# Layer 1's second batch is turned one slot later, and its q and k chunks follow one slot later

## The chip, the cores and the metric

One core of a Trainium2 chip. The metric is the device time of one launch in microseconds, the median of several timed runs. A profile of one further execution gives the trace.

## What is computed

Two transformer layers on x (2 batches of 512 tokens, 144 channels), both modulated by a conditioning vector. Layer 0 ends in a mixture of four experts (top two), layer 1 in a plain MLP. What matters here is the attention of layer 1:

```python
x = x + gate_a[:, None, :] * _attn(_modulate(_ln(x), shift_a, scale_a), w_qkv, b_qkv, w_proj, b_proj)

def _attn(x, w_qkv, b_qkv, w_proj, b_proj):
    qkv = (x @ w_qkv + b_qkv).reshape(b, n, 3, H, HD)      # H = 16 heads of HD = 9
    scores = jnp.einsum('bhnd,bhmd->bhnm', q, k) * HD ** (-0.5)
    attn = jax.nn.softmax(scores, axis=-1)
    out = jnp.einsum('bhnm,bhmd->bhnd', attn, v)
    return out.transpose(0, 2, 1, 3).reshape(b, n, d) @ w_proj + b_proj
```

## The kernel before, in words

The order of all work is one list of stages, written out by `schedule()`. Each engine walks the same list and issues its own part of each stage, so the list is every engine's program order; semaphores tie the engines together. Counters run over the list: scores and other results that VectorE reads rotate through 3 memory banks (S), those that ScalarE reads through 4 (T).

**Attention** runs in slots (g, k): group g of four heads (0 to 3 are batch 0, 4 to 7 batch 1) and key tile k of four. A slot does two things. For its four heads TensorE makes transposed scores into T banks (L1469), ScalarE takes their exponential (L1237), and one slot later TensorE multiplies them with V (L1280). For a head that is needed later, unit 4g+k+6, TensorE makes four score tiles into S banks (L1450) and VectorE takes the row maximum of each (L1058). Each score into an S bank needs the maximum of three scores before. After every second unit the maxima of a pair are split into two bf16 parts (L820, L824), transposed (L1479), copied by ScalarE (L1244) and written into the query tile by GpSimd's DMAs in layer 1 (L658).

**Side work of VectorE** is kept in a list `beside`; `advance()` does one step of it. Behind a maximum of a slot three steps are done in layer 1 up to unit 15; behind the first two maxima of an even unit the pair's split stands instead. `finish()` does all that is left.

**A turn** (`("turn", l, b, "a")`) makes VectorE finish the list (the layer norm of that batch, L741 to L790, and the split of its last 16 channels, L697 to L711), TensorE transpose the result (L1310 after L700, L1315 after L711) and ScalarE copy it out (L1157, L1159).

**A q/k chunk** (`("qkv", 1, 1, c, c + 1)`, c = 0, 1, 2) is three matmul passes of TensorE into one T bank (L1339, L1341), two copies by ScalarE (L1179, L1180), three split steps on VectorE put into `beside` (L836, L839, L842) and writes to memory by SyncE (L502 for c = 0 and 1, L506 for c = 2). Chunks 0 and 1 hold q and k, chunk 2 the last element of each head of both. The chunk 3 to 4 makes V (L1347, L1349, L1187).

**The loads of batch 1 of layer 1** stand behind slot (1,3) and (2,3) in the list (`PIECES_AT`), two pieces of four head pairs each. For each piece SyncE waits for all seven writes, then issues six loads of keys (L432) and six of queries (L441); GpSimd issues the other six queries (L441), behind its part of the pair of slot (1,2). In layer 1 SyncE has no wait on slots between, so it starts the first piece as soon as the writes are in. TensorE waits for the first piece ahead of the first score of unit 16, in slot (2,2).

The lists that the change touches are these:

```python
after[0, 1] = [("turn", l, 1, "a")]
after[0, 2] = [("qkv", l, 1, 0, 1)]
PIECES_AT = (((0, 3), (1, 3)), ((1, 3), (2, 3)))
```

Of the kernel before, what the change touches and what calls it, by code (L numbers as in the profile page):

```python
# [68 lines left out]
def schedule():  # L69

    s = [("heat", 30, 2), ("ada", 0, 0), ("ln", 0, 0), ("warm", 28), ("turn", 0, 0, "a"), ("ln", 0, 1),
         ("qkv", 0, 0, 0, QKV), ("ada", 0, 1), ("warm", 12), ("ada", 0, 2), ("warm", 10), ("turn", 0, 1, "a"),  # L80
         ("warm", 5), ("qkv", 0, 1, 0, QKV), ("warm", 14)]
    for u in range(UNIT_LEAD):
        s += [("max", 0, u)] + ([("ada", 1, u)] if u < 3 else [])
    for l in range(L):
        n0 = B * l


        after = {(4, 3): [("osplit", l, 0)], (5, 0): [("turn", l, 0, "a")], (6, 1): [("proj", l, 0), ("ln", l, 2)],
                 (7, 1): [("turn", l, 0, "b")]}
        if l == 0:  # L90
            after[7, 2] = [("gate", 0)]
        else:
            after[0, 1] = [("turn", l, 1, "a")]
            after[0, 2] = [("qkv", l, 1, 0, 1)]
            after[0, 3] = [("qkv", l, 1, 1, 2)]
            after[1, 0] = [("qkv", l, 1, 2, 3)]
            after[1, 2] = [("qkv", l, 1, 3, QKV)]
        for g in range(B * HG):
            for k in range(NT):
                s += [("slot", n0, g, k)] + after.get((g, k), [])  # L100
        s += [("tail", n0, 0), ("tail", n0, 1), ("tail", n0, 2), ("osplit", l, 1)]
        if l == 0:

            s += [("fc1", 0, 0, 0, CHH), ("turn", 0, 1, "a"), ("ybias", 0), ("fc2", 0, 0, 0, 2), ("proj", 0, 1), ("ln", 0, 3),
                  ("fc2", 0, 0, 2, NT), ("fc1", 0, 1, 0, CHH), ("turn", 0, 1, "b"), ("fc2", 0, 1, 0, 2),
                  ("gate", 1), ("fc2", 0, 1, 2, NT)]

            s += [("ln", 1, 0), ("fc1", 1, 0, 0, CHH - 1), ("turn", 1, 0, "a"), ("ybias", 1), ("fc1", 1, 0, CHH - 1, CHH),
                  ("qkv", 1, 0, 0, QKV), ("fc2", 1, 0, 0, NT), ("fc1", 1, 1, 0, 5), ("max", B, 0),
                  ("fc1", 1, 1, 5, 7), ("max", B, 1), ("fc1", 1, 1, 7, CHH)]  # L110

            for j in range(NT):
                s += [("max", B, 2 + j), ("fc2", 1, 1, j, j + 1)]
            s += [("ln", 1, 1)]
        else:
            s += [("mlp1", 0, 0, 0, 1), ("turn", 1, 1, "a"), ("proj", 1, 1), ("ln", 1, 3), ("mlp1", 0, 0, 1, CH1),
                  ("mlp2", 0), ("turn", 1, 1, "b"), ("mlp1", 1, 0, 0, CH1), ("mlp2", 1)]
    return s


SCHED = schedule()
LATE0, LATE1 = 10, 6
LATE_FROM = 8
# [1385 lines left out]
```

## Time and profile before

| | us |
|---|---|
| median of 3 timed runs | 409.8 (409.56 to 411.72) |
| profiled execution, its time | 403.91 |
| profiled execution, its span | 401.8 |
| TensorE busy | 347.7 (87% of the span) |
| VectorE busy | 296.9 (74%) |
| ScalarE busy | 215.2 (54%) |
| mean granted TensorE clock | 0.97 of full |

The span runs from the first to the last instruction of the program; 2.1 us of the execution lie around it. Layer 1's attention starts at 260.2 us. All times below are microseconds from the start of the span. A row of the timeline gives start, duration, engine, line, operation, written and read tiles, count, and in brackets the engine's idle time before it with what ended that.

### The profile page before, as it was taken

The numbers are of one execution on the slowest core, as the hardware profiler recorded it, in microseconds if no ns is written. First come the engines' busy times: TensorE is split into PE (matmuls) and PEld (weight loads), VectorE is DVE, ScalarE is ACT, GpSimd is POOL, SyncE is SP. The second block draws the span as 40 slices with busy tenths as digits, with TensorE's granted clock in tenths as the row PEclk, the third lists the DMA queues.
The fourth block names the chain that finished last, engine by engine and source line by source line (L and its number), as shares of the span: only waits on it lengthen the run. The fifth ranks groups of instructions, "written<-read, shape, count | busy, mean of one in ns | idle before, by whom it ended". The sixth has DMA issues, their size and how long they took to land.

```text
span 401.8 us, 6383 instructions
## 1 busy us (share of the span) xinstructions
PE 347.7 (87%) x2087; PEld 155.6 (39%) x2087; DVE 296.9 (74%) x845; ACT 215.2 (54%) x441; POOL 109.2 (27%) x202
## 2 busy tenths in 40 slices
PE   8788989888978987999999977839798898977996
PEld 5445331222222332676847625503132222322555
DVE  7971898999979756283598166796989998973733
ACT  2344137788858766316164230236778887787330
POOL 5409995887545000000000001111145221110000
PEclk9899987999989999999999999977999999999999
DMA  7034763355214000000002440000332000000001
GB/s 192 10 85 104 185 137 87 88 174 146 90 34 88 11 2 0 0 2 1 2 0 49 117 101 0 2 0 0 83 123 66 2 3 0 3 0 2 1 2 59
DMA packets 20492, 20.62 MB, mean 51 GB/s; under 512 B 6614, under 2 KB 17323, under 8 KB 20459
## 3 DMA queue, kind: packets, MB, share of 16 engines
q1 hardware_dynamic: 14366, 17.23, 15.9%
q0 software_dynamic: 4448, 2.14, 2.7%
q10 hardware_dynamic: 1644, 0.85, 0.8%
q8 instruction: 17, 0.28, 0.3%
q14 instruction: 17, 0.13, 0.1%
HBM read 15.84 MB, written 4.14 MB: 50 GB/s over the span
## 4 chain that ended last, share of the span: by engine, by line
PE 49%; DVE 39%; issue 4%; ACT 3%; DMA 2%; SPq 1%; DVEq 0%; ACTq 0%
DVE nmax L1058 22%; PE bank L1422 11%; PE bank L1406 8%; PE bank L1280 6%; PE bank L1450 5%; PE bank L1432 3%; PE bank L1487 2%; PE bank L1409 2%; DVE hN L790 2%; DVE hN L750 2%; PE bank L1373 1%; PE bank L1363 1%; PE bank L1329 1%; PE bank L1456 1%; PE bank L1310 1%
## 5 line engine op out<-in xcount | busy, mean ns | idle before, releaser
L1058 DVE TENSOR_REDUCE nmax<-bank 128x1 f32<-128x512 f32 x256 | 163.0, 682 | 29.6 <-PE bank L1450 28.8
L1237 ACT ACTIVATE prob<-bank 128x512 f32<-128x512 f32 x256 | 132.3, 604 | 35.9 <-PE bank L1469 28.4
L1450 PE MATMUL bank<-Ks,Qs 54*128 54x512 bf16 x256 | 84.6, 396 | 25.9 <-DVE nmax L1058 22.7
L1469 PE MATMUL bank<-Qs,Ks 56*128 56x512 bf16 x256 | 80.6, 396 | 2.4 <-DMA Qs<-mT 1.4
L1280 PE MATMUL bank<-prob,Va 128*32 128x512 f32 x512 | 71.3, 630 | 3.5 <-ACT prob L1237 2.6
L658 POOL DMA_DIRECT2D Qs<-mT x32 | 17.7, 555 | 201.0 <-ACT mT L1244 201.0
L1450 PEld LDWEIGHTS bank<-Ks,Qs 54*128 54x128 bf16 x256 | 19.6, 94 | 102.1 <-DVE nmax L1058 82.0
L1211 ACT ACTIVATE big<-bank 128x512 f32<-128x512 f32 (+1 forms) x46 | 27.5, 597 | 57.4 <-PE bank L1409 57.4
L1422 PE MATMUL bank<-w,big 128*128 128x144 f32 (+1 forms) x320 | 43.8, 303 | 2.2 <-DVE nmax L1058 2.2
L1422 PEld LDWEIGHTS bank<-w,big 128*128 128x128 f32 (+1 forms) x320 | 37.5, 189 | 7.6 <-DVE nmax L1058 2.8
L1406 PE MATMUL bank<-hTb,w 128*128 128x512 f32 x72 | 37.0, 595 | 0.0
L1020 DVE SCALAR_TENSOR_TENSOR y<-bank,cw,y 128x144 f32<-128x144 f32 x32 | 11.7, 367 | 29.0 <-PE bank L1422 28.8
L1469 PEld LDWEIGHTS bank<-Qs,Ks 56*128 56x128 bf16 x256 | 18.5, 94 | 10.1 <-ACT prob L1237 3.0
L1244 ACT ACTIVATE mT<-bank 16x128 bf16<-16x128 bf16 x32 | 8.5, 265 | 25.1 <-PE bank L1479 25.0
L1280 PEld LDWEIGHTS bank<-prob,Va 128*32 128x32 f32 x512 | 10.2, 109 | 21.2 <-issue 10.8
L1409 PE MATMUL bank<-hSb,wstk 99*128 99x512 bf16 (+1 forms) x46 | 17.5, 380 | 0.0
L1406 PEld LDWEIGHTS bank<-hTb,w 128*128 128x128 f32 x72 | 13.2, 190 | 10.9 <-ACT big L1211 7.7
L1432 PE MATMUL bank<-wfc,big 128*128 128x144 f32 (+1 forms) x80 | 13.1, 306 | 0.0
L750 DVE SCALAR_TENSOR_TENSOR hN<-x,mv,mod 128x144 f32<-128x144 f32 x32 | 11.5, 368 | 1.8 <-ACT mod L1138 0.8
L1310 PE MATMUL bank<-ident,hN 128*128 128x128 f32 x32 | 5.6, 302 | 8.1 <-DVE stN L700 8.1
L1084 DVE RECIPROCAL rec<-bank 128x16 f32<-128x16 f32 x16 | 4.1, 258 | 11.1 <-PE bank L1487 10.8
L1487 PE MATMUL bank<-ident,oT 128*128 128x128 f32 x64 | 10.5, 287 | 1.7 <-DVE oT L1078 1.7
(178 smaller groups left out, 449.9 us busy)
## 6 DMA issues: line engine op xcount, KB each, us to landing
qk_parts<-prob SPq DMA_DIRECT2D x8, 192.0 KB
mod<-modulation SPq DMA_DIRECT2D x5, 288.0 KB, 4.6
Ks<-qk_parts SPq DMA_DIRECT2D x12, 108.0 KB
Qs<-qk_parts SPq DMA_DIRECT2D x24, 54.0 KB
Qs<-qk_parts SPq DMA_DIRECT2D x36, 36.0 KB
w<-in_L_cond_w_dram SPq DMA_DIRECT2D x3, 432.0 KB, 4.0
w<-in_L_cond_w_dram SPq DMA_DIRECT2D x4, 288.0 KB, 2.9
qk_parts<-staged SPq DMA_DIRECT2D x4, 192.0 KB
```

The costliest lines, as they stand in the source:

```text
L750: ins = V.scalar_tensor_tensor(hN[:, k, :], x[:, b, k, :], mv[:, b, k, 0:1], mod[l][:, b, scale, :], ALU.subtract, ALU.mult)
L1058: V.tensor_reduce(nmax[:, half, q * NT + tile:q * NT + tile + 1], bank[:, :], AX.X, ALU.max, negate=True).then_inc(s_free, 1)
L1211: A.activation(hmid[0:rows, c, :], bank[0:rows, :], ACT.Gelu_apprx_tanh).then_inc(t_free, 1)
L1237: A.activation(probs[:, k % 2, j ^ 1, :], bank[:, :], ACT.Exp, scale=SCALE).then_inc(t_free, 1)
L1280: ins = M.matmul(O_BANK[OW * j:OW * (j + 1), :], Va[b][:, k, h0 + j, :], probs[:, k % 2, j, :], start=(k == 0), stop=(k == NT - 1), skip_g ...
L1406: M.matmul(bank[0:rows, :], w[:, lo:lo + rows], h[:, :], start=True, stop=False)
L1409: M.matmul(bank[0:rows, :], stacked(name, lo, lo + rows), s[:, :], start=False, stop=True)\
L1422: ins = M.matmul(bank[:, 0:C], hmid[r0:r1, c, at], w2[r0:r1, chunk * C:(chunk + 1) * C], start=(c == parts[0][0]), stop=(c == parts[-1][0]))
L1432: ins = M.matmul(bank[:, 0:C], hmid[0:rows, c, k * P:(k + 1) * P], wfc2[0:rows, c, :], start=(c == 0), stop=(c == CH1 - 1))
L1450: M.matmul(bank[:, :], Qs[b][rows, p, tile * P:(tile + 1) * P], Ks[b][rows, p, :], start=True, stop=True).then_inc(s_full, 1)
L1469: M.matmul(bank[:, :], Ks[b][rows, p, k * P:(k + 1) * P], Qs[b][rows, p, :], start=True, stop=True).then_inc(t_full, 1)
L1487: ins = M.transpose(bank[:, q * P:(q + 1) * P], oT[:, gn % 2, q * P:(q + 1) * P], ident[:, :])
```

## The change

In layer 1 the turn of batch 1 moves from behind slot (0,1) to behind slot (0,2), and each of the three q/k chunks moves one slot on: behind (0,3), (1,0) and (1,1). The chunk that makes V stays behind (1,2), and the loads stay behind (1,3) and (2,3).

```diff
         else:
-            after[0, 1] = [("turn", l, 1, "a")]
-            after[0, 2] = [("qkv", l, 1, 0, 1)]
-            after[0, 3] = [("qkv", l, 1, 1, 2)]
-            after[1, 0] = [("qkv", l, 1, 2, 3)]
+            after[0, 2] = [("turn", l, 1, "a")]
+            after[0, 3] = [("qkv", l, 1, 0, 1)]
+            after[1, 0] = [("qkv", l, 1, 1, 2)]
+            after[1, 1] = [("qkv", l, 1, 2, 3)]
             after[1, 2] = [("qkv", l, 1, 3, QKV)]
```

## Rows read from the trace of the kernel before

**Rows 1.** The page: chain that ended last by engine; costliest group.

```profile
PE 49%; DVE 39%; issue 4%; ACT 3%; DMA 2%; SPq 1%; DVEq 0%; ACTq 0%
...
L1058 DVE TENSOR_REDUCE nmax<-bank 128x1 f32<-128x512 f32 x256 | 163.0, 682 | 29.6 <-PE bank L1450 28.8
```

**Rows 2.** Windows: stretch, length, busy us (instructions) per engine, granted clock, DMA share, GB/s.

```profile
116.00:118.00 2.00, 2.00 (x12) 0.39 (x11) 1.46 (x4) 0.60 (x1) 0.00 (x0) 0.50 0.00 0
...
264.00:266.00 2.00, 0.79 (x8) 0.28 (x12) 1.90 (x11) 0.60 (x1) 0.27 (x1) 0.99 0.02 2
...
268.00:270.00 2.00, 0.00 (x0) 0.00 (x0) 1.89 (x8) 0.00 (x0) 0.00 (x0) 0.50 0.00 0
...
276.00:278.00 2.00, 2.00 (x14) 0.56 (x8) 0.47 (x1) 0.27 (x1) 0.57 (x2) 0.95 0.00 0
```

**Rows 3.** Timeline of VectorE from the last norm step to chunk 0's split.

```profile
272.31 0.22 DVE L711 TENSOR_TENSOR stN<-rest,stN 128x64 bf16<-128x64 f32 x1
...
273.83 0.69 DVE L1058 TENSOR_REDUCE nmax<-bank 128x1 f32<-128x512 f32 x1 [1.30 <-PE bank L1450]
...
275.19 1.28 DVE L1058 TENSOR_REDUCE nmax<-bank 128x1 f32<-128x512 f32 x2
...
278.37 0.69 DVE L1058 TENSOR_REDUCE nmax<-bank 128x1 f32<-128x512 f32 x1 [1.90 <-PE bank L1450]
...
279.25 0.69 DVE L836 TENSOR_TENSOR big<-big 128x512 f32<-128x512 f32 x1 [0.19 <-ACT big L1180]
```

**Rows 4.** Timeline of TensorE: the turn, slots (0,3) and (1,0), slot (2,2).

```profile
271.68 1.11 PE L1310 MATMUL bank<-ident,hN 128*128 128x128 f32 x4 [3.83 <-DVE stN L700]
...
279.12 0.39 PE L1450 MATMUL bank<-Ks,Qs 54*128 54x512 bf16 x1 [0.34 <-DVE nmax L1058]
...
281.86 0.39 PE L1450 MATMUL bank<-Ks,Qs 54*128 54x512 bf16 x1
...
302.97 0.39 PE L1450 MATMUL bank<-Ks,Qs 54*128 54x512 bf16 x1
...
304.46 1.06 PE L1280 MATMUL bank<-prob,Va 128*32 128x512 f32 x8
```

**Rows 5.** Timeline of VectorE around the V chunk of slot (1,2).

```profile
292.67 1.27 DVE L1058 TENSOR_REDUCE nmax<-bank 128x1 f32<-128x512 f32 x2
294.10 0.26 DVE L1084 RECIPROCAL rec<-bank 128x16 f32<-128x16 f32 x1 [0.16 <-PE bank L1487]
...
295.87 3.18 DVE L1058 TENSOR_REDUCE nmax<-bank 128x1 f32<-128x512 f32 x5 [1.17 <-PE bank L1450]
```

**Rows 6.** Timeline of TensorE in layer 0, slot (5,0) with its turn.

```profile
115.57 0.44 PE L1450 MATMUL bank<-Ks,Qs 54*128 54x512 bf16 x1 [1.87 <-DVE nmax L1058]
...
115.95 1.93 PE L1280 MATMUL bank<-prob,Va 128*32 128x512 f32 x8
...
119.32 0.39 PE L1450 MATMUL bank<-Ks,Qs 54*128 54x512 bf16 x1
```

**Rows 7.** Timeline of SyncE's queue: chunk 2's writes, keys, queries.

```profile
289.63 1.95 SPq L506 DMA_DIRECT2D qk_parts<-big  x3
293.12 2.08 SPq L432 DMA_DIRECT2D Ks<-qk_parts  x6
295.56 2.28 SPq L441 DMA_DIRECT2D Qs<-qk_parts  x6
```

**Rows 8.** GpSimd's six query loads of the first piece: time from issue to landing.

```profile
DMA to landing us min/median/max: 2.5/2.6/4.1
```

**Rows 9.** Timeline of VectorE in layer 0, behind that turn.

```profile
119.74 2.48 DVE L1058 TENSOR_REDUCE nmax<-bank 128x1 f32<-128x512 f32 x4 [2.28 <-PE bank L1450]
```

**Rows 10.** Timeline of GpSimd: its first query load.

```profile
295.24 0.56 POOL L441 DMA_DIRECT2D Qs<-qk_parts  x1
```

**Rows 11.** DMA issues of 255 to 320: count, KB of each, time to landing.

```profile
Qs<-qk_parts POOLq DMA_DIRECT2D x12, 36.0 KB, 2.3
```

**Rows 12.** Windows: columns as in the second group, while both queues load.

```profile
294.00:298.00 4.00, 3.59 (x31) 1.66 (x31) 2.69 (x6) 2.86 (x6) 3.67 (x8) 1.00 0.48 145
```

## The prediction

> **What bounds the kernel now.** I read the page first. Its chain of work that ended last gives TensorE 49% and VectorE 39%, and the largest single piece of it is the row maximum of the scores, 682 ns each [rows 1]. So the attention stages are paced by VectorE's 128 row maxima per layer (four to a slot), and time is won or lost there where VectorE stands idle or does other work between two maxima. Then I went to the stretch that the change touches, the start of layer 1's attention, first by windows, then by the timelines of VectorE and TensorE, last by SyncE's own queue, because the moved stages end in transfers.
>
> In the windows TensorE is thin on work from 262 us (0.79 of 2 us at 264 to 266), does nothing from 268 to 270, and its granted clock stands at 0.50 (1.2 GHz) there; it is back at 0.95 on the mean of 276 to 278 [rows 2]. On VectorE [rows 3] the layer norm of batch 1 is done step by step between the maxima of slots (0,0) and (0,1). What is left of it runs bare, up to 272.53, because the turn makes VectorE finish the list. TensorE meanwhile waits 3.83 us for it [rows 4]: the turn stands ahead of slot (0,2) in its order, so it can't make the next scores. The bill comes to VectorE next: 1.30 us idle before 273.83, 1.90 before 278.37 (TensorE does the probabilities times V, a transpose and the q chunk at the low clock first), 0.19 before 279.25 [rows 3]. Until 293.9 VectorE is then full; at the V chunk of slot (1,2) it loses 0.16 and 1.17 more [rows 5]. Together 4.72 us of idle.
>
> **What the change moves, part by part.** Nothing is added or removed: the same instructions stand one slot further on, the turn behind (0,2), chunks 0, 1 and 2 behind (0,3), (1,0) and (1,1). The V chunk stays behind (1,2).
>
> *The turn.* The side list holds 22 steps at the start of slot (0,0) (3 for the last tile of layer 0, 19 of norm and split). Slots take three steps behind each maximum that has no pair split beside it: 6, 12, 6. In before 18 are covered by slots (0,0) and (0,1) and 4 run bare; now these 4 (L700 to L711) lie behind the third and fourth maxima of (0,2). That saves VectorE no work, only about 0.1 us of gaps between dependent steps, which I set at nothing. VectorE goes straight on at 271.4 with the four maxima of (0,2), whose first three scores TensorE can now make as banks come free. In before these four took 273.83 to 276.47, 2.64 us; with the 1.0 us of steps VectorE is through at about 275.0.
>
> TensorE's fourth score of (0,2) needs the bank of the first, so it comes at about 272.05. Behind it stand the probabilities times V, a pair transpose, eight transposes of the turn, and then the first score of (0,3). The same sequence at the same low clock stands once in layer 0: from 115.57 to 119.32, 3.75 us [rows 6]. So that score comes at 275.8, its maximum some 0.5 later, 276.3: VectorE is idle for 1.3 us, in place of the first 1.30. The stall is moved, not removed. Its four maxima take 2.5 us, to 278.8. The q chunk now stands behind (0,3): from the fourth score of a slot to the first of the next with a chunk between took 2.74 us (279.12 to 281.86) [rows 4], so from 277.0 to 279.75, with its maximum at 280.2. That is 1.4 us idle, in place of 1.90 and 0.19.
>
> *The chunks.* Their matmuls, ScalarE copies and VectorE splits are the same. From slot (1,0) on VectorE has a split of 1.8 us per slot again and covers TensorE, as before. New is that the split of chunk 2 falls behind the third maximum of (1,2), beside the V chunk, and fills the 0.16 and 1.17 us. VectorE's idle time is then 2.7 us for 4.72: at slot (1,3) it is 2.0 us ahead, 0.7 of it already at the end of chunk 2's split.
>
> *What hangs on the chunks: SyncE's queue.* Chunk 2's split releases three writes to memory; behind them in SyncE's order stand the wait for all writes, six loads of keys and six of queries; GpSimd loads six more queries. The first score of slot (2,2) needs them all, since unit 16 is batch 1's first. In before the writes were issued at 289.63, the first load at 293.12, 3.49 us later, and the queries until 297.84 [rows 7]; TensorE began that score at 302.97 with no wait for a transfer shown [rows 4], so the lateness had cover. Now chunk 2's split comes six maxima and a pair split later in VectorE's work: the third maximum of (1,2) ended at about 293.3 [rows 5] and less 0.7 that is 292.6, where chunk 2 ended at 289.6 before. Writes at 292.6, first load at 296.1. The last query load starts 4.34 us behind the first load, and lands after 2.5 to 4.1 us, median 2.6, if it is like GpSimd's six of the same tile [rows 8]; SyncE's own landings are not shown. I take the median: 296.1 + 4.34 + 2.6 = 303.0; with the slow end 304.5, with the fast 302.9.
>
> Without the loads that score would stand at 302.97 - 2.0 = 300.95. So TensorE waits about 2.0 us there, nothing behind it in its order can pass, ScalarE and VectorE run dry, and the whole gain goes: net 0.0 us at that score. Its waiters are the maxima of unit 16, and through them the chain to the end.
>
> *The clock.* A wait of that size has a price of its own. In layer 0 TensorE sat idle for 1.87 us before 115.57 [rows 6], the clock stood at 0.50 from 116 to 118 [rows 2], the eight matmuls with V took 1.93 us in place of the 1.06 at 304.46 [rows 4, 6], and VectorE then waited 2.28 us [rows 9]. For slot (2,2) the bounds are nothing (the clock holds), 0.87 (the V matmuls alone) and 2.28 (all of it, but there eight transposes stood behind, here a pair's and four). I take 1.2, nearest to 0.87.
>
> **Sum.** -2.0 (idle of VectorE) + 2.0 (loads) + 1.2 (clock) = +1.2 us on the profiled execution: span 401.8 to 403.0, time 403.91 to 405.1. The median of the timed runs, 409.8, lies 5.9 above that execution; I add the same 1.2 to it: **411.0 us**.
>
> **Rivals.**
> *The queues get in each other's way.* GpSimd's six loads stood 2.1 us behind SyncE's first (295.24 for 293.12 [rows 7, 10]), held by its own wait for a transpose; now both wait for the same writes and start together. Six of 36 KB [rows 11] at the 145 GB/s of 294 to 298 [rows 12] are 1.5 us of the engines' time. If SyncE's queries wait for all of that, they land at 304.5, the slow end above: +1.5 + 1.2 = +2.7, 412.5 us. It decides once the last landing comes later than about 303.9. For it: one of GpSimd's six took 4.1 us when both queues ran [rows 8]. Against: the engines were busy only about half of that stretch, 0.48 [rows 12].
> The Trainium skill states this as a rule (DMA: Bandwidth & Descriptors, "Issuing engines are not separate DMA queues"): transfers started by different engines run on the same 16 DMA engines and interleave, and a second issuer saves only issue time. By that rule this rival's 412.5 is nearer than my 411.0; the median landing of 2.6 us beside a busy SyncE queue speaks for 411.0.
> *The clock holds.* The wait of 2 us is there, but TensorE's clock stays at 1.00: net 0.0, 409.8 us. For it: 1.00 was held over several waits of about 1 us. Against: layer 0's 1.87 us.
> *The loads are in time.* If they land by about 301, the gain of 2.0 stays: 407.8 us. It needs a last landing 4.9 us after the first load, when the last issue alone starts 4.34 after it. The only way is a chain of writes much shorter than 3.49.
> *The low clock lasts into slot (0,3).* If the clock is not back at about 276, V matmuls and q chunk run at 1.2 GHz: 0.87 for the former and about as much again for the chunk and its scores, some 2 us later at chunk 2, loads and all: with 1.2 it makes 413.0 us. Against: after layer 0's same sequence the score at 119.32 took 0.39 us [rows 6], full speed.
>
> **How the numbers follow.** Forecast 0.45 (its own range 410.2 to 412.0), queues 0.18, clock holds 0.19, loads in time 0.08, low clock lasts 0.10. About 0.5% is what a measurement of this kernel can tell from no change: 407.75 and 411.85 are the marks. Faster takes half of the loads in time and a little of a clock that falls nowhere: 0.08. Slower takes the queues, the lasting clock and the upper edge of the forecast: 0.33. The same: 0.59. The range leaves out most of the loads in time and the tail of the lasting clock: 408.3 to 413.2, where the unknown landing (302.9 to 304.5) and the clock (0 to 2.28) set the width.
>
> **What would show it.** Right: TensorE's wait before the turn shrinks from 3.83 to under 1 us; VectorE's idle before (0,3) and (1,0) is 1.3 and 1.4, and the 1.17 at the V chunk is gone; SyncE's last three writes are issued near 292.6; TensorE waits for a transfer of Qs or Ks at slot (2,2), with a clock of 0.50 behind it. Wrong: no such wait (then the loads are in time), or a VectorE gap of 3 us or more before slot (1,0) (the low clock lasts).

## The result, and the profile after

The changed kernel takes 409.04 us in the median of 20 runs, the kernel before 407.91 in 20 runs; the ratio is 1.0099, with a 95% interval of 1.0061 to 1.0136. The change makes the kernel about 1.0% slower. (Executions of every kernel here fall into a faster and a slower state: this ratio and those below compare the faster ones alone, and the profiles of e4 and e6 were taken in the slower.) The two medians are only 1.13 us apart, 0.28%, so I read the size of the loss from the trace. I had forecast +1.2 us, 0.3%: the sign is right, the size is too small, and the time is nearer to the rival that I gave a chance of 0.18, though the experiments don't show that it came about in that rival's way.

The profiled execution has a span of 408.7 us, 6.9 longer. I don't read the change from that: 3.43 us of it stand ahead of layer 1's first maximum in a slot, which starts at 264.16 where it started at 260.73, and up to there both kernels issue the same instructions. From that maximum on the change can be read with no such offset. The yardstick for everything below is the stretch from it to the first maximum of unit 17 (slot (2,3)), behind the loads. Timeline of VectorE, the kernel before, both ends:

```profile
260.73 0.69 DVE L1058 TENSOR_REDUCE nmax<-bank 128x1 f32<-128x512 f32 x1
...
306.83 0.69 DVE L1058 TENSOR_REDUCE nmax<-bank 128x1 f32<-128x512 f32 x1
```

That is 46.10 us. The same timeline of the changed kernel, with the stalls between:

```profile
264.16 0.69 DVE L1058 TENSOR_REDUCE nmax<-bank 128x1 f32<-128x512 f32 x1
...
278.03 0.21 DVE L711 TENSOR_TENSOR stN<-rest,stN 128x64 bf16<-128x64 f32 x1
280.09 2.48 DVE L1058 TENSOR_REDUCE nmax<-bank 128x1 f32<-128x512 f32 x4 [1.84 <-PE bank L1450]
283.85 0.69 DVE L1058 TENSOR_REDUCE nmax<-bank 128x1 f32<-128x512 f32 x1 [1.28 <-PE bank L1450]
...
295.47 0.68 DVE L842 TENSOR_TENSOR big<-big 32x512 bf16<-32x512 f32 x1
296.08 0.67 DVE L1058 TENSOR_REDUCE nmax<-bank 128x1 f32<-128x512 f32 x1
296.68 0.23 DVE L1084 RECIPROCAL rec<-bank 128x16 f32<-128x16 f32 x1
296.95 0.31 DVE L1086 TENSOR_TENSOR oN<-bank,rec 128x144 f32<-128x144 f32 x1
297.30 3.18 DVE L1058 TENSOR_REDUCE nmax<-bank 128x1 f32<-128x512 f32 x5
...
308.70 0.69 DVE L1058 TENSOR_REDUCE nmax<-bank 128x1 f32<-128x512 f32 x1 [3.89 <-PE bank L1450]
...
313.09 0.26 DVE L1084 RECIPROCAL rec<-bank 128x16 f32<-128x16 f32 x1 [1.76 <-PE bank L1487]
313.39 0.31 DVE L1086 TENSOR_TENSOR oN<-bank,rec 128x144 f32<-128x144 f32 x1
313.73 3.18 DVE L1058 TENSOR_REDUCE nmax<-bank 128x1 f32<-128x512 f32 x5
```

The stretch is 49.57 us, 3.47 longer, and nothing is won back or lost behind it: from its end to that of the span both kernels take 95.0 us (401.8 - 306.83 and 408.7 - 313.73). The reader sees three things. Ahead of slot (1,3) the 1.90 and the 1.17 of [rows 3, 5] are gone or smaller; its first maximum stands 33.14 us behind the first one (297.30 - 264.16), in before 35.14 (295.87 - 260.73): **2.0 us ahead**. Then 3.89 us of idle at unit 16, where before had none, and 1.76 at the reciprocal of that slot.

Timeline of TensorE, the changed kernel: slot (0,2) with the turn, then slot (2,2):

```profile
275.49 0.60 PE L1450 MATMUL bank<-Ks,Qs 54*128 54x512 bf16 x1 [1.53 <-DVE nmax L1058]
...
277.97 1.12 PE L1310 MATMUL bank<-ident,hN 128*128 128x128 f32 x4
...
279.45 0.60 PE L1450 MATMUL bank<-Ks,Qs 54*128 54x512 bf16 x1
...
308.06 0.61 PE L1450 MATMUL bank<-Ks,Qs 54*128 54x512 bf16 x1 [3.60 <-DMA Qs<-qk_parts]
...
309.99 1.93 PE L1280 MATMUL bank<-prob,Va 128*32 128x512 f32 x8
```

The 3.83 us in front of the turn [rows 4] are gone. A new wait of 3.60 us stands in front of slot (2,2), and its releaser is a transfer of queries. Behind it the matmuls with V take 1.93 us, not 1.06 [rows 4]. Windows of the changed kernel say why (columns as in [rows 2]):

```profile
304.00:306.00 2.00, 0.46 (x8) 0.00 (x0) 0.81 (x2) 0.73 (x2) 0.28 (x1) 1.00 0.59 172
306.00:308.00 2.00, 0.00 (x0) 0.00 (x0) 0.00 (x0) 0.00 (x0) 0.00 (x0) 0.82 0.59 160
308.00:310.00 2.00, 1.94 (x10) 0.40 (x10) 1.30 (x4) 1.26 (x3) 0.00 (x0) 0.50 0.56 156
```

From 306 to 308 all engines stand still and only the DMA engines work; then the granted clock is 0.50. SyncE's queue in the changed kernel, with the start of each group:

```profile
296.18 1.96 SPq L506 DMA_DIRECT2D qk_parts<-big  x3
299.62 2.21 SPq L432 DMA_DIRECT2D Ks<-qk_parts  x6
302.20 2.06 SPq L441 DMA_DIRECT2D Qs<-qk_parts  x6
```

Set against the first maximum, the writes go out at 32.02 us where [rows 7] have 28.90: 3.1 later though VectorE is ahead. And GpSimd's first query load in the changed kernel no longer waits for its own transpose, but for the same writes:

```profile
299.89 0.56 POOL L441 DMA_DIRECT2D Qs<-qk_parts  x1 [3.58 <-DMA qk_parts<-big]
```

On the page of the changed kernel the chain that ended last now has 4% of transfers and 3% of SyncE's queue, at VectorE's expense [rows 1]:

```profile
PE 49%; DVE 36%; issue 4%; DMA 4%; SPq 3%; ACT 3%; DVEq 0%
```

### The profile page after: what moved, and what is told of

Its sections match the earlier page's. It is cut to its first block, busy times and chain, and to the rows that moved or that the text cites. A ratio compares the mean times of both kernels' runs of the same rounds, so it can differ in the third digit from the quotient of the medians.

```text
span 408.7 us, 6383 instructions
## 1 busy us (share of the span) xinstructions
PE 351.8 (86%) x2087; PEld 156.7 (38%) x2087; DVE 296.8 (73%) x845; ACT 215.1 (53%) x441; POOL 109.3 (27%) x202
## 4 chain that ended last, share of the span: by engine, by line
PE 49%; DVE 36%; issue 4%; DMA 4%; SPq 3%; ACT 3%; DVEq 0%
DVE nmax L1058 20%; PE bank L1422 11%; PE bank L1406 8%; PE bank L1280 6%; PE bank L1450 5%; PE bank L1432 3%; PE bank L1487 2%; PE bank L1409 2%; DVE hN L790 2%; DVE hN L750 2%; DMA Qs<-qk_parts 2%; PE bank L1373 1%; PE bank L1456 1%; DMA Qs<-mT 1%; PE bank L1363 1%
## 5 line engine op out<-in xcount | busy, mean ns | idle before, releaser
L1450 PE MATMUL bank<-Ks,Qs 54*128 54x512 bf16 x256 | 85.6, 400 | 30.5 <-DVE nmax L1058 23.5
L1469 PE MATMUL bank<-Qs,Ks 56*128 56x512 bf16 x256 | 82.1, 399 | 4.4 <-DMA Qs<-mT 2.1
L1280 PE MATMUL bank<-prob,Va 128*32 128x512 f32 x512 | 72.2, 638 | 3.6 <-ACT prob L1237 2.6
L658 POOL DMA_DIRECT2D Qs<-mT x32 | 17.7, 555 | 203.7 <-ACT mT L1244 203.7
L1406 PE MATMUL bank<-hTb,w 128*128 128x512 f32 x72 | 38.5, 616 | 0.0
L1487 PE MATMUL bank<-ident,oT 128*128 128x128 f32 x64 | 11.4, 305 | 1.7 <-DVE oT L1078 1.7
L1432 PEld LDWEIGHTS bank<-wfc,big 128*128 128x128 f32 (+1 forms) x80 | 10.6, 188 | 3.3 <-issue 1.3
```

The source lines that it names most:

```text
L1280: ins = M.matmul(O_BANK[OW * j:OW * (j + 1), :], Va[b][:, k, h0 + j, :], probs[:, k % 2, j, :], start=(k == 0), stop=(k == NT - 1), skip_g ...
L1406: M.matmul(bank[0:rows, :], w[:, lo:lo + rows], h[:, :], start=True, stop=False)
L1432: ins = M.matmul(bank[:, 0:C], hmid[0:rows, c, k * P:(k + 1) * P], wfc2[0:rows, c, :], start=(c == 0), stop=(c == CH1 - 1))
L1450: M.matmul(bank[:, :], Qs[b][rows, p, tile * P:(tile + 1) * P], Ks[b][rows, p, :], start=True, stop=True).then_inc(s_full, 1)
L1469: M.matmul(bank[:, :], Ks[b][rows, p, k * P:(k + 1) * P], Qs[b][rows, p, :], start=True, stop=True).then_inc(t_full, 1)
L1487: ins = M.transpose(bank[:, q * P:(q + 1) * P], oT[:, gn % 2, q * P:(q + 1) * P], ident[:, :])
```

## The experiments

My theory after the result: the turn's new place gains 2.0 us; chunk 2's later split makes the first piece late and takes 3.7; the halved clock behind the wait takes 1.8. The rivals: that the turn itself costs something in its new place, and that the clock's fall is harmless. All stretches in one table, each from two starts on VectorE's timeline:

| kernel | first maximum | unit 17's first | stretch | ratio to before (95%) |
|---|---|---|---|---|
| before | 260.73 | 306.83 | 46.10 | |
| changed | 264.16 | 313.73 | 49.57 | 1.0099 (1.0061 to 1.0136) |
| e1, TensorE busy at the wait | 261.31 | 309.58 | 48.27 | 1.0018 (0.9984 to 1.0052) |
| e2, without GpSimd's six loads | 261.83 | 309.90 | 48.07 | one run |
| e3, chunk 2 alone moved | 258.60 | 308.98 | 50.38 | 1.0122 (1.0074 to 1.0170) |
| e4, chunk 2 put back | 263.30 | 311.54 | 48.24 | 0.9970 (0.9907 to 1.0034) |
| e5, small first piece | 267.72 | 317.32 | 49.60 | 1.0108 (1.0039 to 1.0177) |
| e6, e5 and busy at the wait | 268.57 | 315.76 | 47.19 | 1.0108 (1.0048 to 1.0168) |
| e7, e6 and busy in slots (0,0) to (0,2) | 260.28 | 305.73 | 45.45 | 1.0047 (0.9999 to 1.0094) |
| e8, before and busy there | 263.83 | 308.74 | 44.91 | 1.0031 (0.9991 to 1.0071) |
| e9, e8 mended | 263.61 | 308.53 | 44.92 | 0.9992 (0.9949 to 1.0036) |
| e10, e9 and V chunk earlier | 263.59 | 307.93 | 44.34 | 0.9935 (0.9898 to 0.9973) |
| e11, changed without the first piece | 261.39 | 305.33 | 43.94 | 0.9952 (0.9900 to 1.0004) |

Each stretch is of one execution. e8 and e9 issue the same instructions in it and agree to 0.01 us; the stretches of e4 and e6 are read for where the time goes, not ranked. Whole spans are not compared: behind unit 17, where most of these kernels issue the same instructions again, before, changed, e5 and e10 take 95.0 us, but e1, e2, e3, e9 and e11 take 96.4 to 97.1. In these five the granted clock falls to 0.50 there once more (e3 from 364 to 368 us; before has 1.00 in that part).

### e11: without the loads

```diff
                 for n, piece in pieces_after(stage):
+                    if (n, piece) == (B + 1, 0):
+                        continue
                     sp.wait_ge(qk_out[n], QK_WRITES * 16)
...
-                    if (n, piece) in POOL_PIECES:
+                    if (n, piece) in POOL_PIECES and piece:
...
-                                pe.wait_ge(qk_in[n][piece], 16 * (LOADS - by_pool))
-                                if by_pool:
+                                if (n, piece) != (B + 1, 0):
+                                    pe.wait_ge(qk_in[n][piece], 16 * (LOADS - by_pool))
+                                if by_pool and piece:
```

> The changed kernel without the loads of the first piece (left out: all keys and queries of batch 1's first four head pairs in layer 1 keep layer 0's values) and without the wait for them. If the moved turn gains 2.0 us and only the loads take it away, with the clock's fall behind them, the stretch to unit 17 is 44.1 us (46.1 before, 49.6 changed) with the clock at 1.00 at slot (2,2), and the time is 0.4 to 0.5% below before. If the turn's new place costs something later, the time is level with before or above.

The stretch is 43.94 us, 2.16 below before, the ratio 0.9952 (its interval just touches 1). The turn's new place costs nothing later: its gain is real and stays as long as nobody has to wait for the loads. That rival falls.

### e3: chunk 2 alone

```diff
-            after[1, 0] = [("qkv", l, 1, 2, 3)]
+            after[1, 1] = [("qkv", l, 1, 2, 3)]
```

> The kernel before with only the last of the three q and k chunks moved, from behind slot (1,0) to behind (1,1); the turn and the other two chunks stand where they stood. If the lateness of the loads comes from where chunk 2's split falls on VectorE, TensorE waits at slot (2,2) for a transfer though the turn was not touched: the writes go out at about 293.3 from 289.63, the wait is 3 to 4 us, the clock halves, and the stretch from the first maximum of layer 1 to that of unit 17 grows by about 3.5 to 5 us from 46.1. If the loss comes from the turn's new place, this kernel equals before within 0.3%.

One line of the change, without the turn, is enough for the whole loss: ratio 1.0122, stretch 50.38. Timeline of TensorE in e3, slot (2,2):

```profile
303.65 0.39 PE L1450 MATMUL bank<-Ks,Qs 54*128 54x512 bf16 x1 [3.04 <-DMA Qs<-qk_parts]
...
305.36 1.93 PE L1280 MATMUL bank<-prob,Va 128*32 128x512 f32 x8
```

The same wait, the same slow matmuls with V. The idle time expected (3 to 4 us) and the growth (3.5 to 5; measured 4.28) came as stated.

### e1: TensorE kept at work through the wait

```diff
+                                if n == B + 1 and not piece:
+                                    bank = fill_t(t_at)
+                                    for _ in range(32):
+                                        M.matmul(bank[:, 0:2 * P], identb[:, :], ident[:, :].bitcast(BF16), start=True, stop=True)
```

> The changed kernel with 32 idle matmuls (128 columns by 256, their result is overwritten) ahead of TensorE's wait for the first piece at slot (2,2). The loads stay as late as they are, only TensorE is kept at work while it waits. If the halved clock after the wait is a cost of its own (1.8 us in the changed kernel's trace), the granted clock stays at 1.00 behind slot (2,2), VectorE's 1.76 us before the reciprocal of that slot falls to about 0.2, and the time is 1.5 to 2 us below the changed kernel, 0.4 to 0.6% above before. If the clock doesn't matter there, the stretch from layer 1's first maximum to unit 17's stays at 49.6 us.

Timelines of e1, first TensorE, then VectorE:

```profile
301.40 3.67 PE L1447 MATMUL bank<-ident,identb 128*128 128x256 bf16 x32
305.73 0.39 PE L1454 MATMUL bank<-Ks,Qs 54*128 54x512 bf16 x1 [0.66 <-DMA Qs<-qk_parts]
...
307.22 1.06 PE L1280 MATMUL bank<-prob,Va 128*32 128x512 f32 x8
```

```profile
306.15 0.69 DVE L1058 TENSOR_REDUCE nmax<-bank 128x1 f32<-128x512 f32 x1 [4.33 <-PE bank L1454]
...
308.94 0.26 DVE L1084 RECIPROCAL rec<-bank 128x16 f32<-128x16 f32 x1 [0.16 <-PE bank L1491]
```

The loads were even later here, and yet the matmuls with V take 1.06 us, the 1.76 before the reciprocal are 0.16, and from unit 16 to unit 17 pass 3.43 us (309.58 - 306.15), as in before; in the changed kernel 5.03 (313.73 - 308.70). The clock's fall is a cost of its own: 1.60 there and 0.22 more from a score's start to its maximum (0.64 for 0.42 us). The ratio falls to 1.0018. (The stretch stays 2.17 us above before, 0.5% of the time, which is the upper end of that ratio's interval.) The rival that the clock is harmless falls.

### e2 and e5: what makes the landing late

```diff
# e2, at GpSimd's loads and at TensorE's wait for them
-                    if (n, piece) in POOL_PIECES:
+                    if (n, piece) in POOL_PIECES and piece:
...
-                                if by_pool:
+                                if by_pool and piece:
# e5
-PIECES = (((0, 2), (2, NP)), ((0, NP // 2), (NP // 2, NP)))
-PIECES_AT = (((0, 3), (1, 3)), ((1, 3), (2, 3)))
+PIECES = (((0, 2), (2, NP)), ((0, 2), (2, NP)))
+PIECES_AT = (((0, 3), (1, 3)), ((1, 3), (2, 0)))
```

> The changed kernel without GpSimd's six query loads of the first piece (left out: half of batch 1's queries of the first four head pairs keep layer 0's values). If the queues get in each other's way, SyncE's last landing comes 1.5 us earlier, about 6.9 us behind its first load instead of 8.4, and TensorE's wait at slot (2,2) falls from 3.60 to about 2.1 us. If SyncE's own six keys and six queries set the landing, the wait stays at 3.4 to 3.6.

> The changed kernel with the first piece of batch 1's loads in layer 1 cut to two head pairs from four, and the second piece (six pairs) loaded behind slot (2,0). The number of loads ahead of slot (2,2) is the same, their bytes are half (432 KB for 864). If the two queues share what the engines can move, the last landing comes about 6.5 to 7 us behind SyncE's first load instead of 8.4, the wait at slot (2,2) is 1.6 to 2.1 us for 3.60, and the stretch from layer 1's first maximum to unit 17's is 46.5 to 48 us for 49.6. If the time goes by the number of loads and not by bytes, the wait stays at 3.4 us or more.

From SyncE's first load to TensorE's first score are 8.44 us in the changed kernel (308.06 - 299.62), 9.09 in e1 and 7.87 in e3, always with GpSimd's loads beside. In e2 it is 7.15, and the wait 2.32. Timelines of e2, SyncE and TensorE:

```profile
297.29 2.07 SPq L432 DMA_DIRECT2D Ks<-qk_parts  x6
```

```profile
304.44 0.39 PE L1450 MATMUL bank<-Ks,Qs 54*128 54x512 bf16 x1 [2.32 <-DMA Qs<-qk_parts]
```

That is what the queues' rival asked for, 1.3 us less than in the changed kernel, but only 0.7 less than in e3, and it is one run. Half the bytes did not help in e5: 8.61 us, and a wait of 3.77. There GpSimd issued the second piece's queries right behind the first's, twelve in 6.2 us, so both queues still loaded together. But e6 and e7 below issue the same loads as e5, and there it is 7.87 and 7.14 us. Three kernels with the same loads differ by 1.5 us, more than e2 gained, so neither the bytes nor GpSimd's loads are shown to be the cause. In all these kernels SyncE also issues the second piece's loads right behind the first's (in the changed kernel from 304.37 on, 3.7 us before the score); what that traffic costs was not tested and stays open.

The traces also keep the times at which the loads raise the semaphores that TensorE waits for. In the seven kernels where TensorE waits there, its score starts 0.04 to 0.05 us behind the last of SyncE's. This is the time from SyncE's first load to the last landing of its twelve:

| loads of the first piece | us |
|---|---|
| both queues, four head pairs, together | changed 8.39, e1 9.04, e3 7.82 |
| both queues, four head pairs, GpSimd some 2 us later | before 7.87, e4 8.36, e8 7.79, e9 7.99, e10 7.87 |
| both queues, two head pairs | e5 8.56, e6 7.83, e7 7.10 |
| SyncE alone, four head pairs | e2 7.11 |

So the loads of the kernel before took 7.87 us too, and those of the changed kernel 0.5 more. GpSimd's last load landed at 302.08 in before, so the score at 302.97 had 0.9 us of cover.

e5's order had a price of its own, which I had not seen: GpSimd's pair transfers (L658) queue behind the twelve loads. In e6, which is e5 with 16 idle matmuls ahead of the wait, and e7, this shows in front of group 3's transposed scores.

> The same with 16 idle matmuls ahead of the wait at slot (2,2). If the clock is the second part of the loss, it stays at 1.00 behind the wait and the stretch to unit 17 is 46 to 46.5 us, level with before; the time is within 0.3% of before. If the clock had held there anyway, no difference to the kernel without the idle matmuls.

Timeline of TensorE in e6:

```profile
311.91 0.39 PE L1454 MATMUL bank<-Ks,Qs 54*128 54x512 bf16 x1 [1.19 <-DMA Qs<-qk_parts]
...
319.32 0.39 PE L1473 MATMUL bank<-Qs,Ks 56*128 56x512 bf16 x2 [1.10 <-DMA Qs<-mT]
```

Up to unit 17 the clock held as expected, but the stretch is 47.19 us, not the 46 to 46.5. Behind it stand waits on transfers that GpSimd sent late (1.10 us here, 1.30 a slot later), and the granted clock is 0.50 from 322 to 324 us. The ratio stays at 1.0108.

### e4: chunk 2 back beside chunk 1

```diff
-            after[1, 0] = [("qkv", l, 1, 1, 2)]
-            after[1, 1] = [("qkv", l, 1, 2, 3)]
+            after[1, 0] = [("qkv", l, 1, 1, 2), ("qkv", l, 1, 2, 3)]
```

> The changed kernel with chunk 2 put back behind slot (1,0), beside chunk 1; turn and chunks 0 and 1 keep their new places. If only chunk 2 makes the loads late, the wait at slot (2,2) is below 0.7 us, the clock stays at 1.00 there, and the stretch to unit 17's first maximum is 45 to 46.5 us; the time is within 0.3% of before. The two chunks in a row cost VectorE about 1 us of waiting before slot (1,1), and the V chunk of slot (1,2) is no longer covered (about 1 us), so the 2.0 us of gain are not seen either. If the moved turn costs something, the time stays 0.5% or more above before.

No wait for a transfer at slot (2,2), as expected, and the ratio is 0.997, level with before. The profiled execution misses the stretch (48.24 us for 45 to 46.5): two splits in a row on VectorE leave TensorE short of work, and the clock falls there. It is the only execution of e4 with a trace, and the ratio shows no such loss, so how often the clock falls there isn't shown. Windows of e4:

```profile
290.00:292.00 2.00, 0.62 (x6) 0.10 (x2) 2.00 (x4) 1.16 (x3) 0.00 (x0) 1.00 0.10 23
292.00:294.00 2.00, 0.74 (x6) 0.12 (x4) 1.97 (x5) 0.60 (x1) 0.00 (x0) 0.62 0.70 174
294.00:296.00 2.00, 2.00 (x12) 0.41 (x13) 2.00 (x6) 1.79 (x3) 0.00 (x0) 0.50 0.18 52
```

### e7, e8 and e9: the clock at the start of layer 1

e7 and e8 put idle matmuls ahead of scores that wait for VectorE's layer norm. For the kernel before:

```diff
+HOLD = {(2, 0, 0, 3): 2, (2, 0, 1, 2): 8, (2, 0, 1, 3): 6}     # slot and score: idle matmuls ahead of it
...
+                        if stage[1:] + (k4,) in HOLD:
+                            bank = fill_t(t_at + k4)
+                            for _ in range(HOLD[stage[1:] + (k4,)]):
+                                M.matmul(bank[:, 0:2 * P], identb[:, :], ident[:, :].bitcast(BF16), start=True, stop=True)
                         bank = fill_s(s_at + k4)
```

and 32 more ahead of the turn's wait.

> The same with idle matmuls also in the gaps of slots (0,0) to (0,2) (40 in all), where VectorE's layer norm leaves TensorE short of work and the clock halves at 5.6 us behind layer 1's first maximum. If the low clock is what makes VectorE wait 1.84 and 1.28 us before slots (0,3) and (1,0), these fall to about 1.0 and 0.9 and the stretch to unit 17 is 45 us, 1 us below before, the time 0.2 to 0.4% below. If the waits come from the turn's order alone, the stretch stays at 46 us or more.

> The kernel before with idle matmuls in the gaps of slots (0,0) and (0,1) and 32 ahead of its turn. If the clock is what makes VectorE wait 1.30 and 1.90 us there, they fall to about 0.9 and 0.6 and the stretch to unit 17 is 44 to 44.8 us for 46.1, the time 0.3 to 0.5% below before; then the turn's old place with a held clock is the best of all. If idle matmuls delay the scores, the stretch is 46 us or more.

> The kernel before with idle matmuls in the gaps of slots (0,0) and (0,1) and 32 ahead of the moved stage's turn alone (e8 had them ahead of a second turn too, 3.0 us in the tail). If the held clock is worth what e8's stretch showed, the stretch from layer 1's first maximum to unit 17's is 44.9 us for 46.1, nothing is lost behind it, and the time is about 0.3% below before. If e8's stretch was chance, it is 46 us.

The low clock was part of those stalls. e8 has 44.91 us for 46.10. But its 32 matmuls stood ahead of a second turn too, in the tail, some 3 us on the path (98.1 us from unit 17's first maximum to the end, for 95.0), and its ratio came out at 1.0031. e9 has them ahead of the first turn alone: 44.92 again, ratio 0.9992; 0.3% is within its interval, so the time doesn't show it and the trace does. e7 reached 45.45, above the 45 expected, and then lost 2.3 us to the late pair transfers (97.3 us to the end, for 95.0; TensorE waits 1.06 and 1.19 us for them).

### e10: a version that beats both

```diff
-            after[1, 2] = [("qkv", l, 1, 3, QKV)]
+            after[1, 1] = [("qkv", l, 1, 3, QKV)]
```

on top of e9: the q and k chunks stay where they were, the V chunk goes where chunk 2's split covers it.

> The same with the V chunk one slot earlier, behind slot (1,1), where chunk 2's split keeps VectorE at work while TensorE makes it; the turn and the three q and k chunks stand as in before. If the V chunk's 1.2 us before slot (1,3) are waiting of VectorE that such cover removes, the stretch to unit 17 is 44.0 to 44.5 us and the time 0.4 to 0.5% below before. If the loads then come too late, a wait for a transfer of up to 1 us shows at slot (2,2) and the gain over e9 is gone.

The ratio is 0.9935 (0.9898 to 0.9973), the stretch 44.34. Timeline of VectorE in e10:

```profile
276.25 0.69 DVE L1059 TENSOR_REDUCE nmax<-bank 128x1 f32<-128x512 f32 x1 [0.84 <-PE bank L1459]
...
280.05 0.69 DVE L1059 TENSOR_REDUCE nmax<-bank 128x1 f32<-128x512 f32 x1 [1.16 <-PE bank L1459]
...
296.41 3.18 DVE L1059 TENSOR_REDUCE nmax<-bank 128x1 f32<-128x512 f32 x5
...
302.01 3.18 DVE L1059 TENSOR_REDUCE nmax<-bank 128x1 f32<-128x512 f32 x5 [0.47 <-PE bank L1459]
```

The 1.30, 1.90 and 1.17 of [rows 3, 5] are 0.84, 1.16 and none. Against e9 the V chunk's new place is worth 0.58 us of stretch (44.92 - 44.34); the intervals of the two ratios overlap, so the times don't tell the parts of the gain apart. At 302.01 the next limit shows: 0.47 us, behind a wait of TensorE for the pair transfer of GpSimd (0.68 us). That transfer lands at 299.97, while the loads run; in e9 it lands at 300.07, but there TensorE is not yet waiting for it.

## Why the prediction was right or wrong, step by step

- **The turn.** The wait of 3.83 us is gone, and the stall moves to slot (0,3), as stated; 1.84 us and not 1.3. The sequence that I took from layer 0 at 3.75 us took 3.96 (275.49 to 279.45), since the low clock lasted past its end (the score at 279.45 took 0.60 us, layer 0's 0.39 [rows 6]), and the score's maximum came 0.64 behind it, not 0.5. Against that, steps and maxima of slot (0,2) took 3.5 us together (274.75 to 278.24) where I had 3.6 to 3.7: the gaps between dependent steps that I set at nothing were worth some of that.
- **The q chunk's stall** was 1.28 for 1.4, the V chunk's none for none, and the gain at slot (1,3) 2.0 for 2.0. That it fits so well is partly luck: VectorE's idle time fell by 1.6 us (4.72 to 1.84 + 1.28), not by 2.0, and the other 0.4 is mostly gaps of the turn's last steps.
- **Chunk 2 and the writes.** Its split ended 31.99 us behind the first maximum (296.15 - 264.16); 292.6 was 31.9. The first load followed the writes by 3.44, for 3.49.
- **The landing is the term that was mis-sized.** "I take the median: 296.1 + 4.34 + 2.6 = 303.0": measured 8.44 us from the first load in place of 6.94, the slow end that I had named (8.4). The score came 3.7 us beyond the time at which that score was due, for 2.0, and the net at that score is +1.66 for 0.0. Most of the miss lay in the estimate itself: in before the last of SyncE's loads landed 7.87 us after the first, 0.9 beyond my 6.94, and only 0.5 came with the change, which is within the scatter of the landings. I took a median of single transfers where TensorE waits for the last of eighteen. The reason I gave for the slow end, both queues starting at once, is not shown: e2 (7.15) fits it, but e3 with both queues together landed as early as before, and e7 (7.14) as early as e2.
- **The rule.** The Trainium skill (DMA: Bandwidth & Descriptors, "Issuing engines are not separate DMA queues") has transfers of all issuers interleave on the same 16 engines. The changed kernel's time came out on the side that this rule favoured. That it did so for this reason is not shown: GpSimd's loads ran beside SyncE's in before as well, and both together moved 145 GB/s there [rows 12].
- **The clock** cost 1.82 us for 1.2, e1 shows it apart. I had leaned to the V matmuls alone (0.87); pair transpose, oT's four transposes and the score itself ran at the low clock as well, and 2.28 was the nearer bound.
- **Rivals that fell.** The clock did not hold (0.50 from 308 to 314), the loads were not in time, and the low clock did not last into slot (0,3): its V matmuls, from 281.16 on, took 1.07 us, as at full clock [rows 4].
- **The sum:** -2.0 + 3.7 + 1.8 = +3.5 us, which is the stretch's 3.47 and 0.85% of 408; the ratio's interval (0.61 to 1.36%) holds it. I had +1.2. That the 409.04 us lie inside the range of 408.3 to 413.2 is luck: the range stood on a base of 409.8 us, the median of three runs, and the base came out at 407.91. Taken as a change the range ends at +0.83%, below the measured 0.99% though inside its interval. The chances followed the wrong centre: 0.59 for no difference beyond 0.5%, 0.33 for slower, and slower it was.

## What to carry to other kernels

A stage that is moved later takes its transfers with it: count from the step that releases the first write to the last of all loads that the reader waits for, and compare it with how far ahead of the need it lands now (here 0.9 us). For a group of loads, the time to plan with is that of the last to land, not a median of single ones; the kernel before already shows it (7.87 us here, for the 6.94 that I added up). And where a wait on TensorE's path is some microseconds, price the low clock behind it over all that runs in the next slot.

## What I had not expected of the hardware

- The granted clock fell without TensorE standing still: in e4 TensorE was busy for 0.62 of the 2 us from 290 to 292 at a clock of 1.00, and the clock fell in the next 2 us. At the start of layer 1 in before it was busy for 0.79 of the 2 us from 264 to 266 [rows 2], with waits of at most 1.1 us between scores, and the clock was 0.50 from 266 on.
- The time from SyncE's first load to its last landing scattered from 7.8 to 9.0 us over the eight kernels that issue the same eighteen loads (before 7.87, e8 7.79, e1 9.04), and from 7.1 to 8.6 over three with half the bytes (e7, e5).
